# First keys taken out ahead of the second batch's tiles, and the start of an attention kernel reordered

### Which function is being tuned?

```python
# x: (16, 512, 256) fp32, adj: (512, 512), about 1.6% ones, 8 heads of 32
h = maximum(layernorm(x), 0.0)
q = (h @ Wq + bq).reshape(b, n, 8, 32)          # k, v alike
scores = einsum("bqhd,bkhd->bhqk", q, k) / sqrt(32)
scores = scores + (1.0 - adj) * -1e9
attn = softmax(scores, axis=-1)
out = einsum("bhqk,bkhd->bqhd", attn, v).reshape(b, n, 256)
return x + out @ Wo + bo
```

### What does the change do?

The second batch's normalization moves from slots -7 and -6 to slots -6 and -5, behind the eviction of the first keys. Slot -2 has no job any more, and the second batch's jobs that stood in slots -2 to 2 stand in -1 to 3. In slots below 0 each bank's narrow scores wait for that bank's maximum alone. The input x_in, the statistics and the moments have two buffers, and statistics stand in other slots. The q and k biases are loaded ahead of the adjacency. The row c_row (bv·Wo + bo) is computed in slot 5 in the job's bank, and not in slot -5. The last group's first sum stands earlier in its slot.

```diff
-    FIRST_JOBS = {-8: "q0", -7: "k0", -6: "q1", -5: "k1", -4: "v0", -3: "v1"}
+    FIRST_JOBS = {-8: ("q0", 0), -7: ("k0", 0), -6: ("q1", 0), -5: ("k1", 0), -4: ("v0", 0), -3: ("v1", 0), -2: (None, 0),
+                  -1: ("q0", 1), 0: ("k0", 1), 1: ("v0", 1), 2: ("q1", 1), 3: ("k1", 1)}
+    BIAS_SLOT = 5
...
-        x_in = sb("x_in", [P, TT, D])
+        x_in = [sb(f"x_in{i}", [P, TT, D]) for i in range(2)]
...
         def halves_h(s):
             if s == FIRST_SLOT:
                 return [(0, d) for d in range(DT)]
+            if s in (-4, -3):
+                return [(1, s + 4)]
             b, d = s // SLOTS + 2, s % SLOTS - H_AT
-            return [(b, d)] if 0 <= d < DT and has(b) and b > 0 else []
+            return [(b, d)] if 0 <= d < DT and has(b) and b > 1 else []
...
         def stats_slots(b):
-            return tile_slots(b, (-8, -8, -8, -8), (-2, -2, -1, -1), (2, 2, 3, 4))
+            if b < 4:
+                return [None, [-8] * TT, [-1, -1, 0, 0], [1, 1, 2, 2]][b]
+            return [SLOTS * (b - 4) + i for i in (6, 7, 7, 8)]

         def norm_slots(b):
-            return tile_slots(b, (-7, -7, -6, -6), (0, 1, 1, 1), (6, 6, 7, 8))
+            if b < 3:
+                return [None, [-6, -6, -5, -5], [1, 1, 2, 2]][b]
+            return [SLOTS * (b - 3) + i for i in (6, 6, 7, 8)]
...
-            sp.dma_start(adj_raw[:, :, :], adj.rearrange("(t p) k -> p t k", p=P)).then_inc(loaded["adj"], 16)
             for w, src in (("q", bq), ("k", bk)):
                 sp.dma_start(b_col[w][:, :], src.rearrange("(t p) -> p t", p=P),
                              allow_slow_non_contiguous=True).then_inc(loaded["bqk"], 16)
+            sp.dma_start(adj_raw[:, :, :], adj.rearrange("(t p) k -> p t k", p=P)).then_inc(loaded["adj"], 16)
...
             def load_x(b):
-                wait(sp, normed_ready, b * TT)
-                sp.dma_start(x_in[:, :, :], x_tiles[b]).then_inc(x_loaded, 16)
+                wait(sp, normed_ready, (b - 1) * TT)
+                sp.dma_start(x_in[b % 2][:, :, :], x_tiles[b]).then_inc(x_loaded[b % 2], 16)
...
-                wait(pe, max_taken, (n * TT + t) * G)
+                if s >= 0:
+                    wait(pe, max_taken, (n * TT + t) * G)
...
                 for j in range(G):
+                    if s < 0:
+                        wait(pe, max_taken, (n * TT + t - 1) * G + j + 1)
...
-                pe.wait_ge(maskT_ready, TT - 1)
+                pe.wait_ge(job_taken["v1"], 2)
...
-                    mm = pe.matmul(ps_prob[0][:, :D], bv_wide[:, g, :], w_raw["o"][:, g, :], start=(g == 0),
+                    mm = pe.matmul(ps_job[:, :D], bv_wide[:, g, :], w_raw["o"][:, g, :], start=(g == 0),
...
-                if s == -5:
+                if s == BIAS_SLOT:
                     value_bias()
...
-                if s == -9:
+                if s == -8:
                     dve.wait_ge(loaded["adj"], 16)
                     dve.tensor_scalar(mask[:, :, :], adj_raw[:, :, :], 1.0, MASKED,
                                       ALU.subtract, ALU.mult).then_inc(mask_ready, 1)
-                if s == -7:
                     weight_low("v", 3)
...
                 wait(act, job_done[j], b + 1)
+                if s == -7:
+                    act.wait_ge(bias_ready, 1)
...
-            act.wait_ge(bias_ready, 1)
```

More of the change, by code:

```diff
@@ L74, in gnn_attention @@
         c_row = sb("c_row", [P, D])
-        x_in = sb("x_in", [P, TT, D])
-        stats = sb("stats", [P, TT, 6])
-        mean_var = sb("mean_var", [P, TT, 2])
+        x_in = [sb(f"x_in{i}", [P, TT, D]) for i in range(2)]
+        stats = [sb(f"stats{i}", [P, TT, 6]) for i in range(2)]
+        mean_var = [sb(f"mean_var{i}", [P, TT, 2]) for i in range(2)]
         var_eps = sb("var_eps", [P, TT])
@@ L137, in gnn_attention @@
         c_ready = sem("c_ready")
-        x_loaded = sem("x_loaded")
+        x_loaded = [sem(f"x_loaded{i}") for i in range(2)]
         x_first = [sem(f"x_first{t}") for t in range(TT)]
@@ L185, in job_at @@
             if s in FIRST_JOBS:
-                return FIRST_JOBS[s], 0
+                return FIRST_JOBS[s]
             b, f = divmod(s, SLOTS)
@@ L189, in job_at @@
             b += JOB_OF[f]
-            if s < -2 or not has(b) or (j[0] == "o" and b == B - 1):
+            if s < 0 or not has(b) or (j[0] == "o" and b == B - 1):
                 return None, 0
@@ L235, in halves_h @@
                 return [(0, d) for d in range(DT)]
+            if s in (-4, -3):
+                return [(1, s + 4)]
             b, d = s // SLOTS + 2, s % SLOTS - H_AT
-            return [(b, d)] if 0 <= d < DT and has(b) and b > 0 else []
+            return [(b, d)] if 0 <= d < DT and has(b) and b > 1 else []
         def h_bank(b, d):
             return ps_max[1 + d] if b == 0 else ps_max[1]
-        def tile_slots(b, first, second, at):
-            return first if b == 1 else second if b == 2 else [SLOTS * (b - 3) + i for i in at]
         def stats_slots(b):
-            return tile_slots(b, (-8, -8, -8, -8), (-2, -2, -1, -1), (2, 2, 3, 4))
+            if b < 4:
+                return [None, [-8] * TT, [-1, -1, 0, 0], [1, 1, 2, 2]][b]
+            return [SLOTS * (b - 4) + i for i in (6, 7, 7, 8)]
         def norm_slots(b):
-            return tile_slots(b, (-7, -7, -6, -6), (0, 1, 1, 1), (6, 6, 7, 8))
+            if b < 3:
+                return [None, [-6, -6, -5, -5], [1, 1, 2, 2]][b]
+            return [SLOTS * (b - 3) + i for i in (6, 6, 7, 8)]
         def tiles_at(s, slots):
@@ L280, in _ @@
             for t in range(TT):
-                sp.dma_start(x_in[:, t, :], x_tiles[0][:, t, :]).then_inc(x_first[t], 16)
+                sp.dma_start(x_in[0][:, t, :], x_tiles[0][:, t, :]).then_inc(x_first[t], 16)
             def load_weight(w, src):
@@ L333, in _ @@
             load_x(1)
+            load_x(2)
             stack_up(0)
-            load_x(2)
+            load_x(3)
             stack_maxima(0)
@@ L338, in _ @@
                 stack_up(2 * b + 1)
-                if has(b + 3):
-                    load_x(b + 3)
+                if has(b + 4):
+                    load_x(b + 4)
                 stack_maxima(2 * b + 1)
@@ L361, in inverse_deviation @@
                 wait(pool, mean_var_ready, (b + 1) * TT)
-                pool.tensor_scalar(var_eps[:, :], mean_var[:, :, 1], EPS, None, ALU.add).then_inc(rs_step, 1)
+                pool.tensor_scalar(var_eps[:, :], mean_var[b % 2][:, :, 1], EPS, None, ALU.add).then_inc(rs_step, 1)
                 wait(pool, rs_step, done + 1)
@@ L375, in inverse_deviation @@
                 wait(pool, rs_step, done + 6)
-                pool.tensor_tensor(mean_rstd[:, :], mean_var[:, :, 0], rstd[:, :], ALU.mult).then_inc(rs_step, 1)
+                pool.tensor_tensor(mean_rstd[:, :], mean_var[b % 2][:, :, 0], rstd[:, :], ALU.mult).then_inc(rs_step, 1)
                 wait(pool, rs_step, done + 7)
@@ L476, in attend @@
                 if n == 0 and k == 0:
-                    pe.wait_ge(job_taken["k0"], 2)
+                    pe.wait_ge(job_taken["q0"], 2)
                 for j in range(G):
@@ L527, in unit @@
                         pe.wait_ge(minus_ready, DT)
-                        pe.wait_ge(c_ready, 1)
                     pe.matmul(dst[:, :], mask_diag[:, :], maskT[:, k, :], start=True, stop=False)
@@ L569, in job @@
                         wait(pe, job_taken[before], its + 1)
+                    if s == BIAS_SLOT + 1:
+                        pe.wait_ge(c_ready, 1)
                 hi, lo = hT_hi[b % 2], hT_lo[b % 2]
@@ L635, in _ @@
                 add_up(s)
+                if s == LAST_SLOT - 3:
+                    add_last(1)
                 unit(s, 0)
@@ L648, in _ @@
                     turn_adj(2 * s + 19)
-                if s == -5:
+                if s == BIAS_SLOT:
                     value_bias()
-                if s == LAST_SLOT - 3:
-                    add_last(1)
                 if s == LAST_SLOT - 2:
@@ L745, in moments @@
                 elif t == 0:
-                    wait(dve, x_loaded, b * 16)
-                    wait(dve, rs_step, b * STEPS)
-                dve.bn_stats(stats[:, t, :], x_in[:, t, :]).then_inc(stats_ready, 1)
+                    wait(dve, x_loaded[b % 2], (b + b % 2) // 2 * 16)
+                    wait(dve, rs_step, (b - 1) * STEPS)
+                dve.bn_stats(stats[b % 2][:, t, :], x_in[b % 2][:, t, :]).then_inc(stats_ready, 1)
             def aggregate(b, t):
                 wait(dve, stats_ready, b * TT + t + 1)
-                dve.bn_aggr(mean_var[:, t, :], stats[:, t, :]).then_inc(mean_var_ready, 1)
+                dve.bn_aggr(mean_var[b % 2][:, t, :], stats[b % 2][:, t, :]).then_inc(mean_var_ready, 1)
             def layer_norm(s):
@@ L779, in _ @@
                 take_out(s)
+                if s == BIAS_SLOT + 1:
+                    dve.wait_ge(c_done, 1)
+                    dve.wait_ge(loaded["bo"], 16)
```

(3 more changed lines are left out.)

### What did one profiled run look like?

The page is one execution under the profiler, slowest core; times in us unless marked ns, Lnnn a source line. Parts: engine busy times, 40 slices in busy tenths (PEclk is TensorE's granted clock), DMA queues, the critical chain, the costliest instruction groups (busy, mean ns, idle before and its releaser), DMA issues.

```text
span 696.5 us, 13139 instructions
## 1 busy us (share of the span) xinstructions
PE 665.6 (96%) x3833; PEld 381.7 (55%) x3833; DVE 526.6 (76%) x1449; ACT 520.7 (75%) x988; POOL 553.0 (79%) x531
## 2 busy tenths in 40 slices
PE   6678999999999999999999999999999999999798
PEld 6354556555555655555565556555555555555254
DVE  4687778687978879797887878787787877777612
ACT  4329787878788787878878788887878888687652
POOL 4107888889888887988888898988888898687882
PEclk9889999999999999999999999999999999999999
DMA  6433354543525464352546445253644524354502
GB/s 188 93 93 90 78 138 107 155 120 88 138 68 153 105 168 108 95 137 60 152 106 168 108 118 129 65 149 93 166 108 131 135 77 103 79 136 107 138 17 75
DMA packets 61061, 79.11 MB, mean 114 GB/s; under 512 B 9152, under 2 KB 35904, under 8 KB 60992
## 3 DMA queue, kind: packets, MB, share of 16 engines
q1 hardware_dynamic: 60992, 78.29, 43.2%
HBM read 19.01 MB, written 8.39 MB: 39 GB/s over the span
## 4 chain that ended last, share of the span: by engine, by line
PE 78%; DVE 6%; ACT 6%; issue 3%; SPq 2%; DMA 2%; POOL 1%; ACTq 0%; POOLq 0%
PE ps_attn L481 17%; PE ps_prob L533 14%; PE ps_job L581 8%; PE ps_max L457 7%; PE ps_job L598 7%; PE ps_prob L529 7%; PE ps_job L591 6%; PE ps_max L533 4%; PE ps_max L494 4%; DVE masked_out L672 3%; ACT probsT L828 2%; PE ps_max L553 2%; SPq L312 2%; ACT ps_max L841 2%; DMA bk_col<-in_L_gnn_bk_dram 1%
## 5 line engine op out<-in xcount | busy, mean ns | idle before, releaser
L672 DVE CUSTOM_DVE_ANT_0 masked_out<-ps_max,mask 128x512 f32<-128x512 f32 x512 | 325.2, 683 | 26.9 <-PE ps_max L457 25.7
L408 POOL TENSOR_TENSOR sums<-sums,probsT 128x512 f32<-128x512 f32 x248 | 310.1, 1291 | 0.7 <-ACT probsT L828 0.7
L828 ACT ACTIVATE probsT<-ps_prob 128x512 f32<-128x512 f32 x384 | 227.6, 594 | 103.8 <-PE ps_prob L533 101.5
L408 POOL TENSOR_TENSOR sums<-probsT 128x512 f32<-128x512 f32 x128 | 160.7, 1286 | 48.2 <-ACT probsT L828 47.4
L533 PE MATMUL ps_prob<-stacks 98*128 98x512 f32 x384 | 164.8, 429 | 1.9 <-ACT ps_prob L841 1.8
L481 PE MATMUL ps_attn<-probsT,v_sb 128*32 128x512 f32 x1024 | 137.1, 607 | 0.5 <-ACT probsT L828 0.5
L533 PEld LDWEIGHTS ps_prob<-stacks 98*128 98x128 f32 x384 | 72.3, 188 | 110.7 <-issue 63.9
L529 PE MATMUL ps_prob<-maskT,mask_diag 128*128 128x512 f32 x263 | 116.6, 443 | 0.0
L828 ACT ACTIVATE probsT<-ps_max 128x512 f32<-128x512 f32 x128 | 76.6, 598 | 11.3 <-PE ps_max L533 4.4
L457 PE MATMUL ps_max<-parts 32*128 32x512 f32 x512 | 65.8, 501 | 10.7 <-ACT parts L854 5.1
L841 ACT ACTIVATE ps_max<-maskT 128x512 f32<-128x512 f32 x122 | 72.8, 597 | 0.4 <-DVE row_max L672 0.4
(11 more groups left out here) (104 smaller groups left out, 916.3 us busy)
## 6 DMA issues: line engine op xcount, KB each, us to landing
stacks<-parts SPq DMA_DIRECT2D x384, 128.0 KB, 2.4
y<-in_x_dram SPq DMA_DIRECT2D x16, 512.0 KB, 3.9
out_dram<-y SPq DMA_DIRECT2D x32, 256.0 KB, 2.5
x_in<-in_x_dram SPq DMA_DIRECT2D x15, 512.0 KB, 3.8
adj_raw<-in_adj_dram SPq DMA_DIRECT2D x1, 1024.0 KB, 7.7
stacks<-max_rows SPq DMA_DIRECT2D x64, 8.0 KB, 2.2
x_in<-in_x_dram SPq DMA_DIRECT2D x4, 128.0 KB, 2.3
wq_raw<-in_L_gnn_Wq_dram SPq DMA_DIRECT2D x1, 256.0 KB, 4.2
```

Source lines behind the costliest of these rows:

```text
L408: pool.tensor_tensor(sums[g][:, j, :], first, probsT[k][:, j, :], ALU.add).then_inc(added, 1)
L672: dve.tensor_tensor_reduce(masked_out[i % 2][:, :], ps_max[j][:, :], mask[:, t, :], 1.0, -3e38, ALU.add, ALU.max, row_max[n % DT][:, j, t: ...
L828: act.activation(probsT[k][:, j, :], bank_of(q)[:, :], ACT.Exp).then_inc(probs_ready, 1)
```

### What were the times without the change?

| | |
|---|---|
| time, median of 3 runs | 698.7 us (697.11 to 699.9) |
| the profiled execution: time, span | 698.32 us, 696.5 us |
| TensorE busy | 665.6 us (96%) |
| VectorE, ScalarE, GpSimd busy | 526.6, 520.7, 553.0 us |
| chain that ended last | PE 78%, DVE 6%, ACT 6%, issue 3%, SPq 2%, DMA 2% |
| granted TensorE clock, mean | 0.985 of full speed |

### What was expected?

TensorE bounds the steady loop from 90 us, so the gain must come from the first 60 us, where VectorE's maxima then set the pace: 8.3 minus 1.4 is 7 us, giving 691.5 us, range 686.5 to 696.

### Faster or slower?

About level: a run takes 0.45% less time than it did.

| | kernel before | changed kernel |
|---|---|---|
| time, median | 698.86 us (22 runs) | 696.52 us (22 runs, 692.38 to 699.24) |
| ratio, 95% interval | | 0.9955 (0.994 to 0.9971) |
| profiled execution: time, span | 698.32, 696.5 us | 696.77, 695.0 us |
| first narrow scores start | 24.58 | 19.88 |
| first maximum starts | 25.42 | 21.59 |

The kernel is 0.45% faster (the two medians are 2.3 us apart), and not the 7 us that were forecast; 696.52 lies above the range, and the forecast had given a change within 0.5% a chance of 0.14. The last five rows are starts within the profiled execution, from the timelines and chains.

The account below looks back on a forecast made before the run.

Parts of the forecast that it names:

- the 7 us that were forecast: Whole kernel: net gain, 8.3 us at the first exponential minus 1.4 us given back, for 691.5 us.
- the first keys no longer wait for the second batch's tiles: Start: with tiles behind the keys, key eviction can start about 19.5 and not 23.75, worth 4.2 us.
- 1 us for the biases: Start: biases loaded ahead of the adjacency no longer hold up bq_col until 11.60 and hT_hi until 13.42; 1 us.
- VectorE set the pace through the maxima: Between first scores and first exponential: VectorE's maxima set the pace, so work taken off VectorE counts as gain.
- 1 us of gaps between scores: Slots before the first exponential: scores bank by bank remove about 1 us of gaps.
- 0.4 us for c_row: Start, ahead of the first exponential: c_row leaving saves 0.4 us.
- two tiles' statistics and a low part move behind the first exponential: VectorE ahead of the first exponential: spared two tiles' statistics (1.0 us) and one low part (0.7 us).
- 8.3: First exponential: gain in us before anything is given back, from 50.74 to about 42.5.
- the 1.4 us that the forecast had set aside: Behind the first exponential: the job moved from slot 2 to 3 adds about 1.4 us where TensorE is full.
- the way to 702 us: Slower case: late adjacency holds mask and maskT, slots 1 and 2 await the third batch's shift, jobs crowd; slower 0.06.
- ScalarE is busy there without a break: ScalarE from 50.74 to 62: busy without a break, so it may wait again for the next shift; no size given.
- VectorE was said to be done with statistics, mask and weight part before the keys: Start: VectorE's statistics, mask and weight part end before key eviction at about 19.5, so take back none of 4.2 us.

### Why was the prediction right in direction and wrong in size?

In this part "slot 6" is the start of the products with v of slot 6; from there on the slots of both kernels are equally long, so a lead there is what the start has gained. The changed kernel's lead at slot 6 is 2.9 us (76.83 and 79.74), and 7 were forecast.

**What the change gained: the first keys no longer wait for the second batch's tiles.** That was forecast at 4.2 us, plus 1 us for the biases. The keys were taken out 4.70 us sooner (19.05 and 23.75), and this one reordering is all of the gain: with the tiles put back ahead of the keys, and all else of the change left in, slot 6 came 4.27 us later and the kernel took 700.11 us, 1.0024 of the kernel before (1.0004 to 1.0043), where the changed kernel takes 0.9955.

**Main cause of the shortfall: ahead of the first exponential, what was taken off VectorE gained nothing.** The forecast let VectorE set the pace through the maxima, and added 3.1 us for what it was spared: 1 us of gaps between scores, 0.4 us for c_row, and 1.7 us because two tiles' statistics and a low part move behind the first exponential. This is the step that failed. From the first scores to the first exponential the changed kernel takes 26.23 us and the kernel before 26.16. In that stretch 0.87 us were lost up to the first maximum, which VectorE took late, and 0.80 us gained behind it. So the first exponential came 4.63 us sooner and not 8.3: 0.5 us were missing at the keys already and 3.2 us behind them, which is most of the 4 us that are missing at slot 6. The last piece of that stretch shows it best, from the first group's turned maxima to the first exponential: it takes 6.81 us in the changed kernel, and 6.81 us too with those statistics put back ahead of the first exponential. With twelve extra transposes that kept TensorE's granted clock at 1.00 and not 0.50 it took 5.56 us. So TensorE at its lower clock set this piece, and VectorE's statistics did not. The kernel before took 7.06 us for it, at a clock of 0.50 for most of it. What c_row and the low part gave was not tested singly.

**What was lost behind the first exponential: the third batch's statistics, moved one slot later.** The prediction counted their move as a part of those 1.7 us of gain; it was a loss. The statistics feed GpSimd's shift, and the shift feeds a normalization that stands in slot 1 of ScalarE's list, between two exponentials. In the kernel before the shift ended 0.03 us ahead of that normalization. In the changed kernel the first exponential came 4.63 us sooner, the shift only 1.17 us sooner (52.37 and 53.54), so ScalarE, which had no idle time there before, waited 1.72 us. From the first exponential to slot 6 the changed kernel needs 30.72 us where the kernel before needs 29.00; with only the statistics put back to slots -2 and -1 it needs 28.67, and one run took 692.94 us. With the mask put back ahead of the second batch's statistics as well, four runs had a median of 692.43 us (0.9911, 0.9885 to 0.9936). That this is close to the 691.5 that were forecast is luck: its first exponential came at 44.88 and not at 42.5, and of the 1.4 us that the forecast had set aside next to nothing was given back (29.12 us from there to slot 6, and 29.00 before). When TensorE was given more work, so that the first exponential came 2.00 us sooner, the wait grew to 2.13 us and slot 6 came no sooner (77.05 and 76.83). The prediction did name this wait, as something that may come and as a part of the way to 702 us; it gave it no price of its own. Its reading that ScalarE is busy there without a break is not quite right either: in the kernel before it stood idle 0.38 us ahead of 51.72.

**The give-back had the right size for a wrong reason.** 1.4 us were forecast for the job that moves to slot 3, where TensorE is full; 1.72 us were given back (4.63 us ahead at the first exponential, 2.91 at slot 6). With the statistics put back and the job still in slot 3, the stretch is 0.33 us shorter than before. No price of the job shows.

**VectorE was said to be done with statistics, mask and weight part before the keys; it was not.** The input of the second batch landed at 16.39, VectorE made its statistics first and the mask after them, and the weight part ended at 20.35, behind the first scores (19.88). The first maximum came 3.83 us sooner where the first scores came 4.70 us sooner: 0.87 us lost. With the mask ahead of the statistics, in 2.59 us of idle time, the first maximum came 1.26 us sooner and slot 6 1.40 us; against two other executions with the mask in its late place, whose maxima were turned up to 0.77 us sooner than in the changed kernel's own, 0.65 us of it is left. This does not add to the gain from the statistics: with both edits slot 6 came at 74.00, with the statistics alone at 74.01, because a start that was 0.46 us ahead was run off by TensorE at its lower clock.

**Scores bank by bank were to save 1 us of gaps; they saved nothing that shows.** With whole quads awaited again, slot 6 came at 76.31 (76.83 in the changed kernel). VectorE goes from the last maximum of slot -5 straight to a low part and then to the next maximum; the gap that was counted on was already filled there.

**The biases gave less than 1 us.** The tiles' high parts began 1.51 us sooner (11.91 and 13.42), but the first queries were taken out only 0.45 us sooner (16.77 and 17.22): the query job started 1.10 us sooner, at 14.38, and its first matmuls then ran at 0.43 us from start to start, where in the kernel before all of them ran at 0.23. Some of this is chance, for the first batch's tiles were already normalized 0.52 us sooner (9.09 and 9.61) in this execution. In it and the six kernels with an edit, which all load the biases first, the first queries came at 16.67 to 16.99, 0.2 to 0.55 us sooner than before.

**Behind slot 6 the forecast held in the main.** The slots of both kernels are equally long, with TensorE busy 19.9 of 20 us. Single slots are late in either kernel when ScalarE has to wait for a stacking transfer before it can write over its source; in the profiled execution of the changed kernel one such wait made the lead drop from 2.97 to 1.44 us within one slot:

```profile
177.45 0.69 ACT L868 ACTIVATE parts<-ps_job,bq_col 128x512 fp32r<-128x512 f32 x1 [1.85 <-DMA stacks<-parts]
```

In that execution the transfer took 2.94 us, against a median of 2.4 us; that explains 0.5 us of the wait, and why it was issued so late was not traced. Such waits came to 3.1 us in three places in this execution and 1.7 us in two in the kernel before's. At slot 122 the lead was 0.85 us. There TensorE's granted clock fell to 0.50 for about 3 us in the kernel before's execution and not in the changed kernel's: the first products with v of that slot ran for 1.83 and 1.07 us, and the kernel before lost 1.6 us. In a later slot the changed kernel's TensorE waited 0.86 us for GpSimd's sums. So the two profiled spans end 1.5 us apart by several chances that partly cancel. Why the medians over 22 runs are 2.3 us apart, and not the 2.9 us of slot 6, stays open. The last group's sum, which the change also moved, gains nothing that shows: from the products with v of slot 127 to the end of the last output matmul the kernel before took 10.05 us and the changed kernel 10.03.

The way to a slower time that was named began with an adjacency that lands late. That did not come: TensorE turned its first tiles at 12.76 and not 13.08. Its other half, a wait for the third batch's shift, did come in slot 1, and gave back 1.7 us and not all.

### What carries over to other kernels?

When one chain of a start is made shorter, list what else the engines need in the slots behind it, and ask of each when its own chain ends: here the exponentials came 4.6 us sooner and the shift that one engine needs between two of them only 1.2 us sooner, and the difference became a wait. Before work that feeds another engine is put later, look at the place in which that engine reads it, and at how much time it has to spare there (here 0.03 us); that the engine which does the work is busy is no reason by itself. Work taken off an engine counts as gain only where that engine ends last: here two tiles' statistics left a stretch that TensorE set, and its 6.81 us stayed. A gap that a finer wait is to close has to be looked for on the engine that reads: if it has other work between, there is nothing to save.

### What did the runs show of the hardware that was not expected?

GpSimd was slowed beside VectorE. Its first step of the shift (128x4 elements) took 1.11 us while VectorE made the mask (18.56 to 19.75), 0.23 us in the kernel before with the mask already made, and 0.58 us with the mask first and another VectorE instruction, wv_lo, beside it. In both cases the step ended 0.09 us after VectorE's instruction did (19.84 and 19.75, 18.84 and 18.75). The Trainium skill, Advanced Engine Details and Errata, section VectorE Performance Modes, says that VectorE's second memory port is shared with GpSimd and that VectorE instructions which use both ports and GpSimd's block each other; the mask's row agrees with that. Why it was also held up beside wv_lo was not tested.

TensorE's granted clock fell from 1.00 to 0.50, its lower level of 1.2 GHz, after idle stretches of 1.50 and 0.67 us in slots -2 and -1, with the matmuls of 512 columns then 0.43 us from start to start and not 0.23, and came back only in slot 0. Twelve transposes in the idle stretch of slot -2 kept it at 1.00 there. The length of one idle stretch did not tell whether it fell: after 1.82 us in slot 1 of the changed kernel, longer than the 1.50 us, it stayed at 1.00. That the slower clock can take all of a head start of 0.46 us, as with mask and statistics together, was not expected.
